# Self attentions with the keys of P as rows and one PSUM bank per head

**Profile.** The page is one execution under the profiler, slowest core; times in us unless marked ns, Lnnn a source line. Parts: engine busy times, 40 slices in busy tenths (PEclk is TensorE's granted clock), DMA queues, the critical chain, the costliest instruction groups (busy, mean ns, idle before and its releaser), DMA issues. The chain is left out here.

```text
span 1887.0 us, 52153 instructions
## 1 busy us (share of the span) xinstructions
PE 1611.3 (85%) x19972; PEld 957.4 (51%) x19972; DVE 1258.5 (67%) x1969; ACT 966.2 (51%) x1527; POOL 666.9 (35%) x499
## 2 busy tenths in 40 slices
PE   3999999996899999988849769989999999875672
PEld 1445555452233333344624328877777788733442
DVE  4666656564899999954776567766677676037856
ACT  2555555553477777764700025555555566335630
POOL 2330000001111111103030039999899999505200
PEclk9999999998799999998768879999999999886686
DMA  4697978896322222203000175555555552120000
GB/s 169 185 234 220 224 231 212 219 228 173 105 67 68 63 65 66 65 17 150 1 0 1 53 206 153 149 133 144 132 142 147 139 151 68 33 92 1 1 0 11
DMA packets 180453, 213.26 MB, mean 113 GB/s; under 512 B 59176, under 2 KB 153780, under 8 KB 175694
## 3 DMA queue, kind: packets, MB, share of 16 engines
q1 hardware_dynamic: 179728, 211.04, 41.0%
q10 hardware_dynamic: 576, 0.00, 0.0%
HBM read 123.37 MB, written 87.57 MB: 112 GB/s over the span
## 5 line engine op out<-in xcount | busy, mean ns | idle before, releaser
L1137 POOL TENSOR_TENSOR x_r<-x_p 128x1024 f16<-128x1024 f32 x256 | 475.8, 1893 | 52.6 <-ACT x_p L1111 52.2
L1153 DVE TENSOR_REDUCE x_mx<-a_all 128x2 f32<-128x1024 f32 x249 | 304.8, 1224 | 147.0 <-PE a_all L1027 147.0
L1111 ACT ACTIVATE x_p<-s_all 128x1024 f32<-128x1024 f32 x256 | 259.3, 1021 | 161.1 <-PE s_all L1010 156.3
L702 ACT ACTIVATE x_p<-s_all 128x1024 f32<-128x1024 f32 x256 | 261.0, 1023 | 48.7 <-PE s_all L612 41.4
L757 DVE TENSOR_REDUCE x_mx<-a_all 128x1 f32<-128x512 f32 x352 | 229.4, 682 | 15.9 <-PE o_all L623 8.9
L1047 PE MATMUL o_all<-x_v,x_p 64*128 64x129 f16 x4096 | 221.9, 218 | 9.4 <-issue 5.9
L1051 PE MATMUL o_all<-x_v,x_r 64*128 64x65 f16 x4096 | 214.9, 190 | 11.7 <-issue 11.7
L1010 PE MATMUL s_all<-x_q,x_k 64*128 64x256 f16 x3072 | 217.4, 270 | 6.0 <-issue 6.0
L1047 PEld LDWEIGHTS o_all<-x_v,x_p 64*128 64x128 bf16 x4096 | 194.1, 94 | 18.4 <-issue 13.5
L1051 PEld LDWEIGHTS o_all<-x_v,x_r 64*128 64x128 f16 x4096 | 187.9, 95 | 27.9 <-issue 11.3
L1010 PEld LDWEIGHTS s_all<-x_q,x_k 64*128 64x128 f16 x3072 | 166.5, 94 | 43.8 <-issue 10.3
(11 more groups left out here) (332 smaller groups left out, 3174.0 us busy)
## 6 DMA issues: line engine op xcount, KB each, us to landing
values<-vst SPq DMA_DIRECT2D x16, 2064.0 KB, 10.5
x_v<-values SPq DMA_DIRECT2D x32, 1032.0 KB, 5.3
keys<-kst SPq DMA_DIRECT2D x32, 1024.0 KB, 6.6
x_k<-keys SPq DMA_DIRECT2D x128, 256.0 KB, 4.5
x_k<-keys SPq DMA_DIRECT2D x192, 64.0 KB, 2.1
values<-vst SPq DMA_DIRECT2D x16, 528.0 KB, 11.6
x_v<-values SPq DMA_DIRECT2D x32, 264.0 KB, 2.6
cf<-in_ctxT SPq DMA_DIRECT2D x16, 512.0 KB, 9.7
```

The lines of the kernel that those rows point to most:

```text
L702: act.activation(prob[g % NP][:], chip.s_ps[g % 2][:].rearrange("p (c q) -> p c q", q=SQ), ACT.Exp, scale=hd ** -0.5).then_inc(p_ready, 1)
L1111: act.activation(prob[g % NP][:], chip.s_ps[g % 2][:].rearrange("p (c q) -> p c q", q=SQ), ACT.Exp, scale=hd ** -0.5).then_inc(p_ready, 1)
L1137: pool.tensor_tensor(rest[g % NP][:], prob[g % NP][:], hi, ALU.subtract).then_inc(rest_done, 1)
L1153: dve.tensor_reduce(mx[a[1] % 2][:, n // 4, 2 * (n % 4):2 * (n % 4) + 2], chunk_banks(u, g)[:, :].rearrange("p (h c) -> p h c", h=2), AX.X ...
```

**Starting point.**

| what | before |
|---|---|
| median of 3 runs | 1885.26 us (1882.51 to 1890.29) |
| the profiled execution: its time, its span | 1888.92 us, 1887.0 us |
| granted TensorE clock over the span | 0.915 |
| causal self attention: V's first eviction, first exp, last transposes of P begin | 858.3, 885.9, about 931 us |
| second self attention: V's first eviction, last transposes of P, last product with V begin | 1668.8, 1783.3, 1785.5 us |
| select matmuls (two lines), of each stage | 12.2 us of TensorE |
| centring and variance matmuls, second stage | 8.3 and 8.2 us of TensorE |
| scales of the dequantisation (three operations, three times) | 5.2 + 4.9 + 1.4 us of VectorE |
| exp and its row-sum reads, second stage | 29.4 + 13.1 us of ScalarE |
| split of the expert weights by GpSimd, causal stage | 5.3 + 11.8 us, after 24.8 us of waiting for their load |

**Task.**

```python
# layer 0: causal, weights scaled by a spectral norm
qkv = x @ (sigma_param[0] / sigma * W_qkv)
att = einsum('bhqd,bhkd->bhqk', q, k) * hd ** -0.5
att = where(causal == 0, big_neg, att)
x = einsum('bhqk,bhkd->bhqd', softmax(att), v)
...
# layer 1: covariance attention
qc = q - q.mean(axis=-1, keepdims=True)
kc = k - k.mean(axis=-1, keepdims=True)
cov = einsum('bhsd,bhtd->bhst', qc, kc) / D
var_comp = q_var[..., :, None] * k_var[..., None, :] / D
out = einsum('bhst,bhtd->bhsd', softmax(cov + var_comp), v)
```

**Patch.** Q and K stay in their projected place, 32 rows per head, as high and low float16 parts; there are no stacks and no select matmuls. The centring is subtracted from the weights on VectorE instead of by a matmul. Scores are made twice: once from high parts alone with the queries as rows, for the maxima, and once in full with the keys as rows, each head in a PSUM bank of its own and in a 32-row tile of TensorE. The negated maxima are turned once per batch and added to the scores by a matmul with a column of the identity as stationary operand. Exp then needs no bias and gives P with the keys as rows in float32, so P is no longer transposed or split. V has 16 columns of ones beside each head's 16 columns, the product is made in float32 in 32-column tiles, and its result (256 queries) is copied and transposed for the division. A step now is one batch and four heads, 8 instead of 16. The causal diagonal of P is zeroed by GpSimd, and the scales of the dequantisation are made during the projections.

```diff
-def self_attention(chip, tag, weights, select, att, beside, scale=None, mask=None, centre=None, scales=None):
+def self_attention(chip, tag, weights, att, beside, scale=None, mask=None, spread=None, scales=None):
...
+    steps = [(b, g) for b in range(B) for g in range(NG)]
+    NS = len(steps)
+    EX = 2 if mask is not None else 1
...
+        hi = [chip.sb(f"{tag}_hi{i}", [P, NG, TOK], F16, scope) for i in range(2)]
+        lo = [chip.sb(f"{tag}_lo{i}", [P, NG, TOK], F16, scope) for i in range(2)]
+        vf = chip.sb(f"{tag}_vf", [P, NT, NH, 32], F32, scope)
+        ident = chip.sb(f"{tag}_ident", [P, P], F16, scope)
+        nm = [chip.sb(f"{tag}_nm{t}", [P, 4, 32], F16, scope) for t in range(NT)]
+        nmT = [chip.sb(f"{tag}_nmT{b}", [P, SQ], F16, scope) for b in range(B)]
+        prob = [chip.sb(f"{tag}_p{i}", [P, 4, 2, SQ], F32, scope) for i in range(2)]
+        oT = [chip.sb(f"{tag}_oT{i}", [P, SQ], F32, scope) for i in range(2)]
+        rc = [chip.sb(f"{tag}_rc{i}", [P, 2, 4], F32, scope) for i in range(2)]
...
+        pbank = [chip.o_ps[0], chip.o_ps[1], chip.a_ps[0], chip.a_ps[1]]
+        s_heads = chip.s_all.rearrange("p (j k q) -> p j k q", j=4, k=2)
+        a_heads = chip.a_all.rearrange("p (h c q) -> p c h q", h=2, c=2)
+        def nkeys(t):
+            return 1 if mask is not None and t == 0 else 2
+        def first_query(kt):
+            return P if mask is not None and kt == 1 else 0
...
             @block.gpsimd
             def _(pool):
+                for t in range(NT):
+                    pool.memset(nm[t][:], 0.0).then_inc(cleared, 1)
+                pool.memset(vf[:, :, :, 16:32], 1.0).then_inc(cleared, 1)
                 for side in beside:
                     side.work(pool)
+                if mask is not None:
+                    for i in range(NS):
+                        for kt in range(2):
+                            pool.wait_ge(exp_done, 2 * i + kt + 1)
+                            diag = prob[i % 2][:, :, kt, kt * P:(kt + 1) * P]
+                            pool.affine_select(out=diag, in_=diag, compare_op=ALU.is_ge, fill=0.0, base=0,
+                                               pattern=[[0, 4], [1, P]], channel_multiplier=-1).then_inc(selected, 1)
             @block.tensor
             def _(pe):
+                def project(n):
+                    x, g = n % 2, n // 2
+                    if n >= 4:
+                        pe.wait_ge(lo_done, n - 3)
+                    if spread is not None:
+                        pe.wait_ge(centred, 2 * x + 2)
+                    for k in range(KT):
+                        last = pe.matmul(pbank[n % 4][:], w[x][:, k, g * P:(g + 1) * P], chip.xnT[:, k, :],
+                                         start=(k == 0), stop=(k == KT - 1 and spread is None), skip_group_check=True)
+                    last.then_inc(pj, 1)
+                def variances(n):
+                    pe.wait_ge(squared, n + 1)
+                    pe.matmul(pbank[n % 4][:], sp_m[:], sqr[n % 2][:], start=False, stop=True,
+                              skip_group_check=True).then_inc(spread_done, 1)
+                def row_scores(a):
+                    b, g, t = a // 2 // NG, a // 2 % NG, a % 2
+                    keys, queries, n = slice(b * SQ, b * SQ + nkeys(t) * P), slice((2 * b + t) * P, (2 * b + t + 1) * P), nkeys(t) * P
+                    if b == 0:
+                        pe.wait_ge(hi_done, 2 * g + 2)
+                        if a == 0:
+                            pe.wait_ge(v_done, NT)
+                        else:
+                            pe.wait_ge(nm_done, a)
+                        for j in range(4):
+                            r = slice(32 * j, 32 * j + 32)
+                            last = pe.matmul(s_heads[:, j, 0, 0:n], hi[0][r, g, queries], hi[1][r, g, keys],
+                                             start=True, stop=mask is None, skip_group_check=True)
+                        if mask is not None:
+                            for j in range(4):
+                                last = pe.matmul(s_heads[:, j, 0, t * P:(t + 1) * P], mkb[:, 0, :], mkb[:, 1, :],
+                                                 start=False, stop=True, skip_group_check=True)
+                    else:
+                        pe.wait_ge(nm_done, a)
+                        if a == NG * 2:
+                            pe.wait_ge(turn_copied, 1)
+                        for j in range(4):
+                            r = slice(32 * j, 32 * j + 32)
+                            if j == 2:
+                                pe.wait_ge(first_wave, 2 * (a - NG * 2) + 2)
+                            last = pe.matmul(a_heads[:, j // 2, j % 2, 0:n], hi[0][r, g, queries], hi[1][r, g, keys],
+                                             start=(j < 2), stop=(j >= 2 and mask is None), skip_group_check=True)
+                            if j < 2:
+                                last.then_inc(first_wave, 1)
+                        if mask is not None:
+                            for h in range(2):
+                                last = pe.matmul(a_heads[:, :, h, t * P:(t + 1) * P], mkb[:, 0, :], mkb[:, 1:2, :].to_broadcast([P, 2, P]),
+                                                 start=False, stop=True, skip_group_check=True)
+                    last.then_inc(a_ready, 1)
+                def turn(b):
+                    pe.wait_ge(nm_done, (b + 1) * 2 * NG)
+                    pe.wait_ge(lo_done, NQK)
+                    for t in range(2):
+                        last = pe.matmul(chip.a_ps[0][:, t * P:(t + 1) * P], nm[2 * b + t][:].rearrange("p j e -> p (j e)"), ident[:],
+                                         start=True, stop=True)
+                    last.then_inc(turned, 1)
+                def scores(i):
+                    b, g = steps[i]
+                    pe.wait_ge(turn_copied, b + 1)
+                    if i >= 1:
+                        pe.wait_ge(exp_done, EX * i)
+                    for kt in range(2):
+                        q0 = first_query(kt)
+                        keys, queries = slice((2 * b + kt) * P, (2 * b + kt + 1) * P), slice(b * SQ + q0, (b + 1) * SQ)
+                        for part in range(4):
+                            for j in range(4):
+                                r, to = slice(32 * j, 32 * j + 32), s_heads[:, j, kt, q0:SQ]
+                                if part == 0:
+                                    pe.matmul(to, ident[r, 32 * j + g:32 * j + g + 1].to_broadcast([32, P]), nmT[b][r, q0:SQ],
+                                              start=(kt == 0), stop=False, skip_group_check=True)
+                                else:
+                                    kp, qp = ((hi, hi), (hi, lo), (lo, hi))[part - 1]
+                                    last = pe.matmul(to, kp[1][r, g, keys], qp[0][r, g, queries],
+                                                     start=False, stop=(part == 3 and kt == 1), skip_group_check=True)
+                    last.then_inc(s_ready, 1)
+                def values(i):
+                    b, g = steps[i]
+                    if i >= 2:
+                        pe.wait_ge(out_done, i - 1)
+                    if i == 0:
+                        pe.wait_ge(cleared, NT + 1)
+                    if mask is not None:
+                        pe.wait_ge(selected, 2 * i + 2)
+                    else:
+                        pe.wait_ge(exp_done, i + 1)
+                    for kt in range(2):
+                        q0 = first_query(kt)
+                        for j in range(4):
+                            last = pe.matmul(chip.o_ps[i % 2][32 * j:32 * j + 32, q0:SQ], vf[:, 2 * b + kt, 4 * g + j, :],
+                                             prob[i % 2][:, j, kt, q0:SQ], start=(kt == 0), stop=(kt == 1), skip_group_check=True)
+                    last.then_inc(pv_ready, 1)
+                def turned_output(i):
+                    pe.wait_ge(o_copied, i + 1)
+                    for t in range(2):
+                        last = pe.matmul(chip.o_ps[i % 2][:, SQ + t * P:SQ + (t + 1) * P], oT[i % 2][:, t * P:(t + 1) * P], chip.ident[:],
+                                         start=True, stop=True)
+                    last.then_inc(x_ready, 1)
...
+                pe.wait_ge(ld, 16)
+                for n in range(NQK):
+                    project(n)
+                    if spread is not None and n >= 1:
+                        variances(n - 1)
+                    if n == 3 and mask is not None:
+                        pe.wait_ge(mask_made, 2)
+                    a = n - (3 if spread is None else 4)
+                    if a >= 0 and a % 2 == 0:
+                        for t in range(2):
+                            row_scores(a + t)
+                if spread is not None:
+                    variances(NQK - 1)
+                for a in range(2 * NG - (2 if spread is None else 4), 2 * NG):
+                    row_scores(a)
```

(179 more changed lines are left out.)

120 lines of the change are left out of this document (7 added, 113 removed).

**Effect.** Faster: a run takes 2.4% less time than it did.

The kernel after takes 1845.98 us (median of 4 runs, 1842.71 to 1848.38), before 1884.39 us (median of 4): a ratio of 0.9763, 95% interval 0.9732 to 0.9793, or 38 us less. The profiled executions span 1887.0 and 1842.2 us, 44.8 us apart.

| stretch, us | before | after | difference |
|---|---|---|---|
| start to V's first eviction, causal stage | 858.3 | 863.6 | +5.3 |
| to its first exp (projections, maxima) | 27.6 | 33.2 | +5.6 |
| causal loop | 53.3 | 40.1 | -13.2 |
| output projection | 10.8 | 7.2 | -3.6 |
| experts, to the first exp of the wide cross attention | 166.3 | 163.2 | -3.1 |

A forecast was written before the change was run, and what follows sets the result against it. VectorE was taken to hold the second self attention's loop, TensorE the causal one. Second loop minus 20 us, its projections plus 4, causal projections plus 3: net minus 13; with some clock won, 1868 us, range 1846 to 1892.

The forecast's parts named there:

- the attention loop of the second self attention: Second self attention's loop, held by VectorE: without low parts of P, row sums and scales, 77 us becomes 57, minus 20.
- the moved scales: Second loop: the dequantisation scales, 11.5 us of VectorE, move out of the loop into the projections.
- the score matmuls of a step: Second loop: 32 score matmuls per step, estimated at 0.06 us each in four-way tiles, so 2 us.
- the loop's ends: Second loop: 6 us added for the ends to four steps of 6.3 us and four of 4.4 us.
- a low clock: Second loop: about 49 us at full clock and 76 at half; 57 us was taken.
- The causal loop: Causal self attention: 47 us at full clock and 60 at half; likely 50, as before.
- GpSimd was to hold the loop's start: Causal loop: its start is held by GpSimd, which splits the expert weights before it zeroes diagonals.
- The projections: Second stage: lose 12 us select matmuls, 8 us centring, gain maxima and scales, plus 4; causal: plus 3.
- Some clock won: Whole kernel: a TensorE that waits less wins some clock, taking the forecast beyond net minus 13 us to 1868 us.
- The strongest way to be slower: Both loops at half clock, score and exp waits paid in full, causal stage plus 15 us: 1900 us; slower 0.14.

**Why the prediction was right in direction and too small.**

The forecast was 1868 us, range 1846 to 1892, faster with 0.63. The direction was right; the gain was put at 17 us and was 38 us, and 1845.98 us lies just below the range's lower end.

**The main cause was named rightly: the attention loop of the second self attention.** It was to give most of the gain, and it did: 75.3 us before (the prediction took 77), 40.4 after, 34.9 of the 44.8 us between the profiled spans. VectorE was full in it (24.55 of 25 us) and is not any more (3.50 of 17.69 us in the second half). With the new function in this stage alone the kernel already had a ratio of 0.9798, against 0.9763 with both.

**Two things emptied VectorE, and their gains overlap.** With the scales of the dequantisation moved out of the old loop and nothing else changed, the loop took 54.3 us; with the rewriting and the scales left in the loop, 51.0 us; with both 40.4. Alone they are worth 21.0 and 24.3 us, together 34.9 and not 45.3 (the two single ones were measured on another chip than the loops of 75.3 and 40.4 us, where the new loop took 40.7 us). The overlap of 10.4 us has the size of what both remove: before, the product that writes the output read two SBUF tiles while GpSimd dequantised, and lost 16 x (868 - 224) ns = 10.3 us. The prediction counted the moved scales (11.5 us) but not this loss, though the mean of 868 ns stood in the profile before. For the whole kernel the rewriting is the larger part: with it and the scales left where they were, the ratio was 0.9787; with the scales moved alone 0.9867.

**The step that failed: the loop of the second stage at 57 us, a gain of 20 us, with the score matmuls of a step at 2 us, 6 us for the loop's ends and 8 us for a low clock.** The sum was four steps of 6.3 us, four of 4.4 and 6 for the ends, 49 us at full clock, and 57 was taken because the clock might be half. (The terms named for a late step, scores, exp, values and turns, add up to 5.2 to 5.6 us, so 4.4 already took some overlap that was not stated.) Measured, the loop's 40.4 us are 25.9 us for the first four steps, 3.12 for each later one and 2.0 after them. So of the 17 us that were missed, 5 lie in the late steps, 4 in the ends, and the 8 for the clock did not come: the first four steps took about what the sum gave them at full clock, although their clock was 0.50, 0.50, 0.76 and 0.77.

The score matmuls explain the late steps, and in part the clock. The price of 0.06 us each was guessed from 64-row tiles (0.07 us). With four 32-row tiles side by side four matmuls start every 0.11 us, so 32 take 0.9 us and not 2, and at half clock, four every 0.21 us, still only 1.7. With the same number of matmuls reading all 128 rows instead, they took 3.5 us, a late step 5.72 us and the loop 54.1 us: without the tiles 14 of the 35 us would not be there. The Trainium skill, TensorE: Matmul & The Clock Gate, "Part 3: Packing small matmuls — row/col tiling", says that small matmuls in different tiles of the array run concurrently; the trace agrees, 0.11 us for four against 0.44 us. That kernel also shows that the scores were not the only term put too high: with scores of 3.5 us a step, at a clock of 0.97, its loop was still below the forecast's 57 us.

**The causal loop was put at 50 us, "as before", and took 40.1 (before it took 53.3).** The same sum was mis-sized here: 47 us at full clock, and the loop took less at a clock of 0.50 and 0.84. GpSimd was to hold the loop's start, as it splits the expert weights before it zeroes the first diagonals. This did not come, by little: GpSimd ended the split of the expert weights at 897.6 us, idled 0.41 us for the first exp and began its first select at 898.0 us, 1.2 us after that exp had begun. How much this stage gives depends on the old loop, which took 53.3 us on the first chip and 60.6 and 61.6 us on the second. By the ratios, 0.9763 with both stages new and 0.9798 with the second alone, the new causal stage brought some 7 of 45 us, with intervals that overlap.

**The projections.** They were to lose the select matmuls and centring but gain as much in maxima that TensorE waits for: plus 3 and plus 4 us. Measured plus 5.6 and plus 1.1 us. The sum of 7 us was met by luck: in the other profiles of the new function on the second chip the two stretches took 35.5 and 35.7 us, and 45.2 to 47.1 us, so 8 and 3 to 5 us more than before. The lower clock in them (0.86 and 0.85 instead of 0.98 and 0.96) was no term of the prediction.

**The clock.** Some clock won was put at 4 us. The output projections behind the two stages ran at a clock of 1.00 instead of 0.58 and 0.61; the one behind the causal stage became 3.6 us shorter, and all that follows the second loop 5.7 us, 3.1 of them in its output projection. This was the right sign and too small. The strongest way to be slower, half clock in both loops, came true in part (0.50 and 0.65 in their first halves) without making them longer than before.

**What stays open.** Between the wide cross attention and V's first eviction of the second stage 4.2 us were lost. This went with the new causal stage in every profile (45.2, 45.8, 45.3, 45.8 us with it; 41.0, 40.9, 40.6 without); the idle time before the output projection's copies that ended with the load of a bias was 5.9 us instead of 1.9 there. The load was issued 2.7 instead of 0.3 us after the last output of the cross attention, and landed after 3.1 instead of 1.5 us. Why it is later was not tried. Open is also how the clock would have been with other tiles on the same chip, since the kernel with 128 rows ran on a third one.

**What to carry to other kernels.**

Before pricing a loop, look for means well above the median of the same instruction: a small VectorE product of 0.22 us that takes 4.04 us next to a GpSimd instruction is time that moving either of them, or reading PSUM instead, gives back. Gains that remove the same loss don't add, so try each alone before crediting one.

Where the contraction fits into 32 rows, four heads in four row tiles with a PSUM bank each cost here as much as one head over all rows (0.11 us against 0.44 for four); price each at a quarter of a full matmul. Check a loop's sum term by term too: the ends and an allowance for the clock were as large a miss here as the matmuls. And a stage's price includes the clock that it hands to the next one.

**What the runs showed of the hardware that was not expected.**

- The order in which score matmuls were issued mattered little (a late step of 3.19 instead of 3.12 us). Issued head by head, the four heads' first parts still started within one wave, a wave every 0.11 us. The Trainium skill, TensorE: Matmul & The Clock Gate, "The mechanism", says that matmuls start and end in program order; the starts recorded in this run differ from that order. Whether the engine or the record puts them so is not settled by it, but 16 matmuls in 0.43 us can't be one tile's queue after another's at 0.11 us each.
- The granted clock of one stretch was half in one kernel and full in another, with TensorE busy for about as long. In the first half of the causal loop it was 0.50 (0.53 in two other kernels with the same tiles) with TensorE busy 16.35 of 20.18 us in 32-row tiles, and 1.00 with TensorE busy 16.60 of 21.75 us when the same matmuls read 128 rows. But the clock had fallen before the loop in both, at 889 us with the tiles and at 884 us with 128 rows, and with 128 rows it was back at full when the loop began. The two kernels ran on different chips as well, so it is not shown that the tiles are the reason.
- The old causal loop, with TensorE busy for 95% of its first half, ran at 0.52 to 0.54 there in all three profiles, and in its second half at 0.91 on one chip and at 0.60 and 0.61 on another. It took 7 to 8 us longer on the second chip, where before's median was 11.7 us higher (1896.13 against 1884.39); whether the one makes up most of the other was not tried.
